# Attention and expert layer on one core: the last batch's table entries one per tile, four result slots, early metadata later, opening in two pieces

## The chip, the cores and the metric

One Trainium2 chip, one of its cores. The metric is the time of one execution on the device in microseconds (us), as the median of several runs. Engines are named as in the profile: PE is TensorE, PEld its weight loads, DVE VectorE, ACT ScalarE, POOL GpSimd, SP SyncE, which issues most of the DMAs.

## What is computed

Four batches of 512 tokens with 256 features pass through a gated cross-attention (16 heads of 64, 512 context rows) and a mixture of 8 experts with two chosen per token:

```python
x = x + tanh(g_xattn) * tanh(gate) * (attention(norm(norm(x)), ctx) @ w_out + b_out)   # softmax over 512 keys
xt = norm(x)                                       # 2048 tokens x 256
logits = xt @ gate_w.T + gate_b;  top_v, top_i = top_k(logits, 2);  w = softmax(top_v)
act = (xt @ w0[e].T + b0[e]) * silu(xt @ w1[e].T + b1[e])      # 512 wide, for the chosen experts e
x = x + tanh(g_ffn) * sum over the two chosen e of w * (act @ w2[e].T + b2[e])
```

## The kernel before

The program of each engine is written out by hand, with semaphores between them; each engine works through its own list in order. `B` = 4 turns, one per batch, hold `PAIRS` = 8 pairs of heads; a pair has two halves (`duo(i, k, half)`) of two score blocks each, so a turn has 32 slots `g`. Products in the attention use operands split in a high and a low part (`q_hi`, `q_lo` and so on) and take three terms each (`split3`).

**A half.** TensorE makes two score blocks. VectorE takes their maxima (`largest`), ScalarE the exponentials, VectorE the reciprocals of the sums (`inverse`), GpSimd multiplies (`normalise`, line 617). One pair later TensorE transposes the probabilities (line 1417, it waits for all four multiplications of the pair), ScalarE and VectorE each copy half of the transposes to SBUF (lines 785 and 1180), and TensorE multiplies with V (line 1406). In between stand the projections of the next pair's K, Q and V through the one bank `proj`, and at written-out places the previous batch's output projection, layer norm, router and routing.

**Opening.** Before turn 0 SyncE issues the loads of x, the context, the three weight matrices and six small tensors (line 439) in this order. VectorE and ScalarE normalise x, make its two transposed chunks `xn`, and split them and the first weights into high and low parts; TensorE makes K and Q of pair 0 (Q in the bank `ops`). Ahead of turn 0 VectorE forms the product of the two gates, `gg`, which needs `ld_small` (all six small loads) and a tanh on ScalarE.

**Turn 0** also prepares the next batch: statistics of x behind half (1, 0), its power function on GpSimd behind slot 7 (`inv_std`), the norm itself on VectorE behind half (2, 0) (`norm_of`, line 936), and its transposes from pair 2 on.

**The last turn** (batch 3) also closes the books for the first three batches. Each token's two choices are entries in a table in DRAM, sorted by expert, in rows of 128. `full_tiles` (8 short VectorE instructions) counts each expert's full tiles, `early_counts` (6) chooses `EARLY` = 16 tiles out of them, `place_early` (4) places them, and `early_rows` (6) forms their table rows. They stand behind halves (6, 0), (7, 0), (7, 1), and behind the first half of the drain. The drain finishes the last pair and the output projection (line 1379) of the last batch.

**Expert stage.** `NT` = 39 tiles of 128 tokens. A tile needs: a gather of its tokens (GpSimd, indirect DMA, line 688), transposes and a split, two products of 512 columns (line 1342), biases and SiLU, transposes of the result, the product down (line 1585), the bias (VectorE, `result`, line 1303), the weight (ScalarE, `weigh`, line 882), and an add into the output in DRAM (GpSimd, indirect DMA, line 697). Results lie in `yw`, two slots by the tile's number; `result(t)` waits until the add of tile t - 2 has landed, and an add is issued only when the one before it has landed. The tiles' biases are loaded per tile (SyncE, lines 417 and 422), released by instructions of the tiles before.

Tiles 0 to 15 hold tokens of batches 0 to 2 alone. Beside them the last batch is routed: router and counts behind tiles 0 to 3, its 8 table entries (scatters from GpSimd, line 629) two each behind the adds of tiles 4 to 7, a request for the remaining tiles' table rows behind the add of tile 8 (`table_rows(1)`, line 637, waits until all entries have landed; the rows land in the buffer of `z3T`). TensorE turns these rows into columns behind tile 9 (`tiles_to_columns(1)`), VectorE stores them behind tile 10 (`put_tiles`, semaphore `tok_ok`). GpSimd waits for them at tile 12, ahead of the gather of tile 16; so does ScalarE. GpSimd's order at tile t is: gather t + 4, add t, then entries or the request.

## Time and profile before

| | |
|---|---|
| median of 3 runs | 849.54 us (848.96 to 853.43) |
| the profiled execution | 851.61 us, its span 849.9 us |
| busy: PE | 784.9 us, 92% of the span |
| DVE, ACT, POOL | 504.6, 428.5, 440.8 us |
| chain that ended last, by engine | PE 60%, DMA 15%, DVE 11%, ACT 6%, issue 5%, POOL 2% |
| adds into the output on that chain | 13% |

All other numbers come from the profiled execution. A timeline row has the start and the length in us, the engine, the line and the instruction, with "xN" for N merged ones; in brackets stand the idle time of its engine just before it and what ended it. The chain of waits is followed back from the last instruction: at each step to what released it, or to the instruction before it on its engine. In the windows "clock" is the mean clock granted to TensorE, 1.00 being 2.4 GHz. "Landing" is the end of a DMA, counted from its issue.

### The profile page before, as it was taken

To read this page: it belongs to the slowest core of one execution; us is meant where nothing else is said; L and a number is where in the kernel's file an instruction comes from. 1 tells how busy PE (TensorE), PEld (TensorE's weight loads), DVE (VectorE), ACT (ScalarE), POOL (GpSimd) and SP (SyncE) were. 2 spreads that over 40 slices of the span, in tenths; PEclk is the share of its full clock that TensorE was granted. 3 is DMA by queue.
4 is the path that set the end of the run, shared out by engine and by line. 5 is a ranking of instruction groups with operands and counts; after the bars stand their busy time and mean duration, and the time that the engine had idled before them with its cause. 6 is when DMAs were issued, how large, how long until landed. Compare 5 with 4: busy or idle time off the path is not lost.

```text
span 849.9 us, 13682 instructions
## 1 busy us (share of the span) xinstructions
PE 784.9 (92%) x4494; PEld 563.5 (66%) x4494; DVE 504.6 (59%) x977; ACT 428.5 (50%) x971; POOL 440.8 (52%) x301
## 2 busy tenths in 40 slices
PE   3989999999999999999999999978999669999993
PEld 2666666676666667675667666644777558888882
DVE  5676666747677665767755567774456325555552
ACT  4666677626567654665764365543143114343331
POOL 5766666536546763563773353572225444454542
PEclk9999999999999999999999999999999979999998
DMA  6422313312300521410041010074996646666762
GB/s 234 163 76 81 131 63 128 120 50 90 109 1 5 164 82 49 139 61 1 0 168 57 25 51 1 1 216 189 364 340 136 123 105 177 174 172 175 192 179 35
DMA packets 42595, 98.32 MB, mean 116 GB/s; under 512 B 6144, under 2 KB 25856, under 8 KB 41632
## 3 DMA queue, kind: packets, MB, share of 16 engines
q1 hardware_dynamic: 32736, 84.31, 28.8%
q0 software_dynamic: 8640, 10.53, 7.7%
q10 hardware_dynamic: 1152, 2.62, 0.9%
q8 instruction: 39, 0.64, 0.3%
q14 instruction: 28, 0.23, 0.1%
HBM read 70.93 MB, written 26.51 MB: 115 GB/s over the span
## 4 chain that ended last, share of the span: by engine, by line
PE 60%; DMA 15%; DVE 11%; ACT 6%; issue 5%; POOL 2%; SPq 1%; POOLq 0%; ACTq 0%; DVEq 0%
PE proj L1342 14%; DMA out_x<-yw,tok_u 13%; PE trans L1417 11%; PE attn_out L1406 10%; PE scores L1427 8%; PE scores L1342 6%; PE proj L1379 6%; ACT prob L777 3%; DVE nmax L1168 3%; PE attn_out L1585 3%; DMA gw<-in_gate_wT 2%; DVE probT L1180 1%; PE scores L1379 1%; PE scores L1577 1%; DVE k_lo L946 1%
## 5 line engine op out<-in xcount | busy, mean ns | idle before, releaser
L617 POOL TENSOR_TENSOR prob<-prob,rsum 128x1024 f32<-128x1024 f32 x128 | 241.8, 1894 | 233.9 <-DVE rsum L1174 232.8
L777 ACT ACTIVATE prob<-scores,nmax 128x512 f32<-128x512 f32 x256 | 174.7, 692 | 149.5 <-DVE nmax L1168 149.5
L1168 DVE TENSOR_REDUCE nmax<-scores 128x2 f32<-128x1024 f32 x128 | 150.4, 1217 | 6.1 <-PE scores L1427 5.4
L1417 PEld LDWEIGHTS trans<-ident,prob 128*128 128x128 f32 x1024 | 113.5, 141 | 60.0 <-issue 42.8
L1417 PE MATMUL trans<-ident,prob 128*128 128x128 f32 x1024 | 138.4, 277 | 8.1 <-ACT probT L785 6.7
L1406 PE MATMUL attn_out<-probT,v_sb 128*64 128x512 f32 x512 | 125.7, 612 | 0.3 <-ACT prob L777 0.3
L1342 PE MATMUL scores<-wu,xT_hi 128*128 x312 | 122.1, 433 | 2.3 <-DVE xT_lo L946 2.3
L697 POOL DMA_INDIRECT out_x<-yw,tok_u x39 | 62.0, 1589 | 114.8 <-DMA out_x<-yw,tok_u 84.6
L1180 DVE COPY probT<-trans 128x512 f32<-128x512 f32 x128 | 88.0, 688 | 54.6 <-PE trans L1417 53.8
L785 ACT COPY probT<-trans 128x512 f32<-128x512 f32 x128 | 76.4, 597 | 38.5 <-PE trans L1417 38.4
L1585 PE MATMUL attn_out<-w,aT 128*128 x312 | 75.7, 386 | 2.9 <-ACT aT L877 2.0
L1342 PEld LDWEIGHTS scores<-wu,xT_hi 128*128 128x128 f32 x312 | 60.1, 193 | 15.5 <-issue 4.0
L1406 PEld LDWEIGHTS attn_out<-probT,v_sb 128*64 128x64 f32 x512 | 31.2, 137 | 58.3 <-issue 56.3
L882 ACT ACTIVATE yw<-yw,tok_w 128x256 f32<-128x256 f32 x39 | 19.9, 509 | 95.0 <-DVE yw L1303 95.0
L1585 PEld LDWEIGHTS attn_out<-w,aT 128*128 128x128 f32 x312 | 56.9, 192 | 10.8 <-issue 4.3
L1342 PE MATMUL scores<-wu,xT_lo 128*128 x156 | 62.2, 399 | 0.0
L1427 PE MATMUL scores<-k_hi,q_hi 64*128 64x512 f32 x256 | 58.0, 449 | 2.2 <-DVE q_lo L954 1.5
L946 DVE TENSOR_TENSOR xT_lo<-trans,xT_hi 128x256 fp32r<-128x256 f32 x39 | 16.5, 424 | 66.3 <-ACT xT_hi L872 66.3
L777 ACT ACTIVATION_READ_ACCUMULATOR prob<-scores,nmax 128x1 f32 x256 | 52.5, 205 | 0.0
L1427 PE MATMUL scores<-k_lo,q_hi 64*128 64x512 f32 x256 | 51.0, 394 | 0.0
L1427 PE MATMUL scores<-k_hi,q_lo 64*128 64x512 f32 x256 | 50.8, 392 | 0.0
L688 POOL DMA_INDIRECT xg<-z_dram,tok_u x39 | 39.9, 1023 | 20.7 <-issue 10.9
(189 smaller groups left out, 1292.8 us busy)
## 6 DMA issues: line engine op xcount, KB each, us to landing
b_up<-in_b_exp SPq DMA_DIRECT2D x35, 512.0 KB, 4.0
wu<-w_parts_dram SPq DMA_DIRECT2D x7, 2048.0 KB, 16.9
part_raw<-in_w_exp SPq DMA_DIRECT2D x16, 512.0 KB, 3.5
w_parts_dram<-part_hi SPq DMA_DIRECT2D x16, 512.0 KB, 3.9
w_parts_dram<-part_raw SPq DMA_DIRECT2D x16, 512.0 KB, 2.6
b_down<-in_b_exp SPq DMA_DIRECT2D x35, 128.0 KB, 3.2
w<-in_w_exp SPq DMA_DIRECT2D x2, 2048.0 KB, 9.9
z<-in_x SPq DMA_DIRECT2D x4, 512.0 KB, 6.6
```

The costliest lines, as they stand in the source:

```text
L617: nc.gpsimd.tensor_tensor(pv, pv, rsum[:, r, :].unsqueeze(2).broadcast_to([P, 2, S]), ALU.mult).then_inc(p_ready, 1)
L697: nc.gpsimd.indirect_dma_start(out=known(acc, t), out_offset=bass.IndirectOffsetOnAxis(ap=tok_u[:, t:t + 1], axis=0), in_=yw[:, j % 2, :], ...
L777: e = nc.scalar.activation(prob[:, g % 8, h, :], sc[:, s % 2, h, :], ACT.Exp, bias=nmax[:, g % 8, h:h + 1], scale=1.0, accum_out=ssum[:, g ...
L785: nc.scalar.copy(probT[:, kc % 2, 0, :], tps[0][:, :]).then_inc(t_evac[0], 1)
L1168: nc.vector.tensor_reduce(nmax[:, g % 8, :], sc[:, s % 2, :, :], axis=AX.X, op=ALU.max, negate=True).then_inc(max_done, 1)
L1180: nc.vector.tensor_copy(probT[:, kc % 2, 1, :], tps[1][:, :]).then_inc(t_evac[1], 1)
L1342: last = nc.tensor.matmul(out, w(c), v(c), start=m == 0, stop=m == len(terms) - 1)
L1379: last = nc.tensor.matmul(y_to, oT[:, j, rows_t], wo[:, j, :], start=j == 0, stop=j == PAIRS - 1)
L1406: last = nc.tensor.matmul(ops[hrows(h), :], v_sb[:, v % 4, kc, hrows(h)], probT[:, kc % 2, h, :], start=kc == 0, stop=kc == QC - 1)
L1417: last = nc.tensor.transpose(tps[h][:, qc * P:(qc + 1) * P], prob[:, v % 2 * SLOTS + qc, h, kc * P:(kc + 1) * P], ident[:, :])
L1427: last = nc.tensor.matmul(sc[:, s % 2, h, :], qv[hrows(h), k % 2, s * P:(s + 1) * P], kv[hrows(h), k % 2, :], start=m == 0, stop=m == len( ...
L1585: last = nc.tensor.matmul(y_ps, aT[:, c, :], flat(w2[:, e, c, :]), start=c == 0, stop=c == H // P - 1)
```

## The change

- **Table entries:** the last batch's 8 scatters go two behind the add of tile 4 and one behind each of the adds of tiles 5 to 10. The request for the remaining rows moves from behind tile 8 to behind tile 10, the columns on TensorE from behind tile 9 to behind tile 12, their storing on VectorE from behind tile 10 to behind tile 12. ScalarE's wait for them moves from tile 12 to tile 14; GpSimd's stays.
- **Results:** four slots, two in `yw` and two in the dead `x_res`; `result(t)` waits for the add of tile t - 4. The third result waits for the last store of x.
- **Metadata:** `full_tiles` and `early_counts` move behind half (7, 1) of the last turn, `place_early` into the drain, ahead of `early_rows`.
- **Opening:** the norm goes ahead of `c_lo`; each chunk of x gets its high and low part by itself; Q of pair 0 is made in two halves of 256 rows, in two banks, and turn 0 starts behind the first.
- **Turn 0:** the power function behind slot 5 instead of 7, the norm behind half (1, 1) instead of (2, 0).

```diff
-EXP_AFTER, OTHERS_AFTER, ENTRIES_AFTER, ROWS_AFTER, COLUMNS_AFTER = 1, 4, 4, 8, 9
+EXP_AFTER, OTHERS_AFTER, ROWS_AFTER, COLUMNS_AFTER = 1, 4, 10, 12
+ENTRIES_AFTER = {4: range(0, 2), 5: range(2, 3), 6: range(3, 4), 7: range(4, 5), 8: range(5, 6), 9: range(6, 7), 10: range(7, 8)}
...
-PJ_FIRST = [("xT", 0), ("xT", 1), ("K",), ("Q",)]
+PJ_FIRST = [("xT", 0), ("xT", 1), ("K",), ("Q", 0), ("Q", 1)]
...
+        q_halves, q_first = (slice(0, S // 2), slice(S // 2, S)), (ops, tps[0])
+        def y_slot(t):
+            return yw[:, t % UNROLL, :] if t % UNROLL < 2 else x_res[:, t % UNROLL - 2, :]
...
-                    if g == (7 if first else 3) and not last_turn:
+                    if g == (5 if first else 3) and not last_turn:
                         inv_std(ln_at(i, 0))
...
-                    in_=yw[:, j % 2, :], in_offset=None, compute_op=ALU.add).then_inc(added, 16)
+                    in_=y_slot(t), in_offset=None, compute_op=ALU.add).then_inc(added, 16)
...
-                if 0 <= t - ENTRIES_AFTER < QC:
-                    put_entries(t - ENTRIES_AFTER)
+                for n in ENTRIES_AFTER.get(t, ()):
+                    put_entries(n // TOPK, [n % TOPK])
                 if t == ROWS_AFTER:
                     table_rows(1)
...
+            act.wait_ge(pj_free, 1)
+            nc.scalar.copy(x_hi[:, 0, :], xn[:, 0, :]).then_inc(x0_hi, 1)
             act.wait_ge(pj_free, 2)
-            nc.scalar.copy(x_hi[:, :, :], xn[:, :, :]).then_inc(bs_hi, 1)
+            nc.scalar.copy(x_hi[:, 1, :], xn[:, 1, :]).then_inc(bs_hi, 1)
...
-            hi_q(3, 0, first_ps[3])
+            for n, rows_q in enumerate(q_halves):
+                act.wait_ge(pj_ready, 4 + n)
+                nc.scalar.mul(q_hi[:, 0, rows_q], q_first[n][:, rows_q], SCALE).then_inc(qhi_done if n else q0_hi, 1)
             act.wait_ge(ld_small, 16 * 6)
             nc.scalar.activation(tg[:, :], gates[:, :], ACT.Tanh).then_inc(tanh_done, 1)
...
-                if t + AHEAD == EARLY:
+                if t + 2 == EARLY:
                     act.wait_ge(tok_ok, 6)
...
             stats_of(0, z)
+            norm_of(0, z, z)
             dve.wait_ge(bs_hi, 1)
             lo(c_lo[:, :, :], ctx_raw[:, :, :], c_hi[:, :, :]).then_inc(bs_done, 1)
-            norm_of(0, z, z)
...
-                if (k, half) == ((2, 0) if first else (1, 0)) and not last_turn:
+                if (k, half) == ((1, 1) if first else (1, 0)) and not last_turn:
                     norm_of(ln_at(i, 0), z, z)
...
-                if last_turn and (k, half) == (6, 0):
+                if last_turn and (k, half) == (7, 1):
                     steps.append(full_tiles())
-                if last_turn and (k, half) == (7, 0):
                     steps.append(early_counts(steps[-1]))
-                if last_turn and (k, half) == (7, 1):
-                    steps.append(place_early(steps[-1]))
...
             for k, half in DRAIN:
                 duo(B, k, half, main=False)
                 if (k, half) == (0, 0):
+                    steps.append(place_early(steps[-1]))
                     steps.append(early_rows(steps[-1]))
...
-                wait(dve, added, t * 16 - 16)
-                nc.vector.tensor_tensor(yw[:, j % 2, :], y_ps, b_down[:, j % 2, :], ALU.add).then_inc(y_read, 1)
+                wait(dve, added, t * 16 - 16 * (UNROLL - 1))
+                if t == 2:
+                    dve.wait_ge(acc_st, 16 + B * 16)
+                nc.vector.tensor_tensor(y_slot(t), y_ps, b_down[:, j % 2, :], ALU.add).then_inc(y_read, 1)
...
-                if t == COLUMNS_AFTER + 1:
+                if t == COLUMNS_AFTER:
                     put_tiles(1, EARLY, NT - EARLY)
...
+            pe.wait_ge(x0_lo, 1)
             pe.wait_ge(bs_done, 2)
             pe.wait_ge(w_first["q"], 1)
-            proj_qk("q", 0, x_hi, x_lo, first_ps[3])
-            wait_pj(len(PJ_FIRST))
+            for bank, rows_q in zip(q_first, q_halves):
+                split3(bank[:, rows_q], lambda c: wh["q"][:, c, 0:P], lambda c: wl["q"][:, c, 0:P],
+                       lambda c: x_hi[:, c, rows_q], lambda c: x_lo[:, c, rows_q]).then_inc(pj_ready, 1)
+            wait_pj(len(PJ_FIRST) - 1)
             pe.wait_ge(const_ok, 12)
             turn(0, first=True)
```

The low part of x and the two low halves of Q on VectorE are split in the same way, and half (0, 1) of turn 0 waits for the second half of Q.

## Rows read from the trace of the kernel before

**Rows 1.** Windows view, expert stage: us, busy of each engine (instructions), clock, DMA

```profile
640.00:720.00 80.00, 64.34 (x299) 51.18 (x298) 33.38 (x76) 23.18 (x47) 39.22 (x33) 0.91 0.56 131
```

**Rows 2.** Chain of waits, opening: start, length, what it stood on

```profile
6.94 14.54 DMA gw<-in_gate_wT
...
22.05 1.23 DVE nmax L1168
```

**Rows 3.** Timeline of TensorE, opening: start, length, instruction, idle before it

```profile
21.18 0.42 PE L1427 MATMUL scores<-k_hi,q_lo 64*128 64x512 f32 x2
```

**Rows 4.** Timeline of VectorE, turn 0

```profile
46.57 0.69 DVE L1180 COPY probT<-trans 128x512 f32<-128x512 f32 x1
...
55.87 2.39 DVE L936 TENSOR_SCALAR z<-z,mv,rstd 128x256 f32<-128x256 f32 x4
```

**Rows 5.** Timeline of GpSimd, turn 0

```profile
44.90 3.74 POOL L617 TENSOR_TENSOR prob<-prob,rsum 128x1024 f32<-128x1024 f32 x2 [4.73 <-DVE rsum L1174]
...
49.58 2.37 POOL L623 TENSOR_TENSOR part_raw<-part_raw,part_hi 128x1024 fp32r<-128x1024 f32 x1
```

**Rows 6.** Timeline of TensorE, turn 0

```profile
61.96 0.39 PE L1342 MATMUL proj<-wv_hi,c_hi 128*128 128x256 f32 x1 [2.12 <-DVE xn L942]
```

**Rows 7.** Timeline of all engines, opening

```profile
12.64 5.62 POOL L606 TENSOR_TENSOR wk_lo<-oT,wk_hi 128x448 fp32r<-128x448 f32 x4 [4.56 <-ACT wk_hi L734]
...
14.52 1.63 DVE L946 TENSOR_TENSOR x_lo<-xn,x_hi 128x1024 fp32r<-128x1024 f32 x1 [0.46 <-ACT x_hi L740]
```

**Rows 8.** Timeline of VectorE, last turn

```profile
551.23 0.17 DVE L1112 CAST n_i<-counts 128x8 int32<-128x8 f32 x1
...
555.18 2.36 DVE L1168 TENSOR_REDUCE nmax<-scores 128x2 f32<-128x1024 f32 x2
...
568.39 2.28 DVE L1122 TENSOR_SCALAR n_f<-scan 128x8 f32<-128x8 f32 x1
...
571.72 2.35 DVE L1168 TENSOR_REDUCE nmax<-scores 128x2 f32<-128x1024 f32 x2
```

**Rows 9.** Timeline of GpSimd, last turn

```profile
558.17 1.89 POOL L617 TENSOR_TENSOR prob<-prob,rsum 128x1024 f32<-128x1024 f32 x1 [1.64 <-DVE rsum L1174]
...
566.88 3.75 POOL L617 TENSOR_TENSOR prob<-prob,rsum 128x1024 f32<-128x1024 f32 x2
574.70 3.74 POOL L617 TENSOR_TENSOR prob<-prob,rsum 128x1024 f32<-128x1024 f32 x2 [4.07 <-DVE rsum L1174]
```

**Rows 10.** Timeline of TensorE, drain and output projection

```profile
579.68 1.09 PE L1417 MATMUL trans<-ident,prob 128*128 128x128 f32 x8
...
589.41 3.69 PE L1379 MATMUL scores<-wo,oT 128*128 128x256 f32 x16 [0.77 <-ACT oT L791]
```

**Rows 11.** Timeline of TensorE, expert stage

```profile
686.56 0.70 PE L1544 MATMUL scores<-ident,z3T 128*128 128x128 f32 x2 [8.94 <-DMA z3T<-table_dram,tile_u]
...
694.76 0.58 PE L1342 MATMUL scores<-wu,xT_hi 128*128 x1
...
705.09 0.59 PE L1342 MATMUL scores<-wu,xT_hi 128*128 x1
```

**Rows 12.** Chain of waits, expert stage (the table's rows pass through z3T)

```profile
654.45 8.39 DMA out_x<-yw,tok_u
...
671.16 0.73 issue
671.89 7.90 DMA out_x<-yw,tok_u
...
682.48 4.04 DMA z3T<-table_dram,tile_u
```

**Rows 13.** Tile view of the output: issue to landing of all adds

```profile
DMA to landing us min/median/max: 3.6/4.4/12.3
```

**Rows 14.** DMA view, 600 to 700 us: issues, median us from issue to landing

```profile
table_dram<-entry,row_u POOLq DMA_INDIRECT x8, 5.7
```

**Rows 15.** Timeline of SyncE's queue, expert stage

```profile
672.96 0.34 SPq L417 DMA_DIRECT2D b_up<-in_b_exp  x1
```

More of the change, by code:

```diff
@@ L881, in weigh @@
                 w = tok_w[:, t:t + 1]
-                nc.scalar.activation(yw[:, j, :], yw[:, j, :], ACT.Copy, scale=w).then_inc(yw_done, 1)
+                nc.scalar.activation(y_slot(t), y_slot(t), ACT.Copy, scale=w).then_inc(yw_done, 1)
             act.wait_ge(tok_ok, 3)
@@ L1484, in duo @@
                 ahead = main and half == 0 and not (last_turn and k == PAIRS - 1)
-                if main and half == 0:
+                if main and half == 0 and not (first and k == 0):
                     pe.wait_ge(pj_free, pj_at(i, k - 1, ("Q",)) + 1 if k else pj_before(i) - (0 if first else 1))
@@ L1488, in duo @@
                     pe.wait_ge(w_rest["v"], 2 * DC)
+                if main and first and (k, half) == (0, 1):
+                    wait_pj(len(PJ_FIRST))
                 if main:
```

13 lines of the change are left out of this document (10 added, 3 removed).

## The prediction, made before the changed kernel ran

> **What bounds the kernel now.** I read the stage windows first, then the chain of waits, then the timelines of single engines where that chain leaves TensorE. In the four attention turns the chain runs along TensorE nearly without a break, so a VectorE or GpSimd instruction counts only where the chain goes over it. That is so in four places, and the change touches all four. (1) In the opening, up to 22 us, the chain is a DMA of small tensors. (2) Early in turn 0 it goes over a layer norm on VectorE. (3) In the last turn it goes over short bookkeeping instructions on VectorE (the "early metadata"). (4) In the expert stage between 640 and 720 us it goes over the scatter-adds into the output and the table's rows; there TensorE is busy 64.34 of 80 us at a mean clock of 0.91 [rows 1], and this stretch has the most idle time to win. After it TensorE takes a tile per 5.16 us up to the end, with the adds close behind, so what is won before comes through to the end.
>
> **Opening (x and Q in two pieces): 0 us.** The first reduction over scores starts at 22.05. It stands on VectorE behind the product of the gates, which needs all six small loads; the last was issued at 6.94 and landed 14.54 later, at 21.48 [rows 2]. The scores that it reduces were done at 21.18 + 0.42 = 21.60 [rows 3]. Splitting makes them earlier, perhaps by a microsecond, but the loads, their order and the wait stay, so the reduction still starts at about 22.05. The smaller instructions add perhaps ten issues, all ahead of the same wait. Cover: 0.45 us now, more after; without that wait the gain would be about 1 us. Bounds -0.3 to +0.4.
>
> **Turn 0 (norm one half-pair earlier, its power function at slot 5): 0 us, between -1.3 and +1.2.** Now the norm of the next batch takes VectorE 2.39 us from 55.87 [rows 4], delays the reductions behind it, and TensorE later waits 2.12 us for xn [rows 6]. After the change it comes up when VectorE has finished the copy at 46.57 + 0.69 = 47.26 [rows 4]. Its input rstd is no problem: GpSimd is idle for 4.73 us before 44.90 and does the power there. But GpSimd then runs two multiplications without a gap from 44.90 to 48.64, and now directly behind them the part subtraction of 2.37 us (which starts at 49.58 today) [rows 5]. The norm contends with them. If it gets its turn between two of them it runs from 48.6 to 49.8, the next reductions start 2.2 us late, the Q projection behind them waits about 1 us, and the 2.12 us wait goes: net +1.2. If it is kept out until about 51.0 the reductions, which start within 0.3 us of the copy's end today, start 4.7 us late, the Q projection waits 3.6 us, and the later reduction, no longer behind the norm, still starts 1.2 us later than now: net -1.3. Both happen in this trace: a subtraction on VectorE at 14.52 ended at 16.15 in the middle of four unbroken GpSimd instructions [rows 7]; a small scale-and-shift instruction of VectorE at 568.39 took 2.28 us, until 570.67, across the boundary of two multiplications that ran from 566.88 to 570.63 [rows 8, 9]. One row each way, so I take the middle, 0, and keep both ends.
> The Trainium skill (SBUF — State Buffer, section "SBUF: two separate sides") says that whichever of the two engines starts first gets the shared port pair for its whole instruction and the other blocks. By that rule a waiting norm would go ahead of a subtraction that comes up later, which the row at 14.52 bears out and the row at 568.39 does not.
>
> **Last turn and drain (metadata behind the last maxima): -5.0 us.** Two pieces leave the path. From 551.23 to 555.18 the full-tile counts hold up a reduction: 3.95 us. From 568.39 to 571.72 the early counts hold up the last ones: 3.33 us [rows 8]. That is 7.3 us together, but not all of it comes through.
> GpSimd is next. Its multiplications have two table scatters between them, and today it waited 1.64 us ahead of the one at 558.17, from 556.53 on [rows 9]. With the first piece gone it runs back to back, so the fourth multiplication of that pair, on which the transposes wait, ends 1.6 us earlier, at 562.9, not 3.95 earlier. From there nothing else delays the copies (their exponentials are done): half a set of transposes, its copy, the second set and the first scores take about 3.2 us, so the last two reductions start at 566.1 instead of 571.72. Two reductions (2.4), the last exponentials (2.6), a reciprocal (0.2) and the last multiplication (1.9) give its end at 573.2 instead of 574.70 + 3.74 = 578.44 [rows 9]. The transposes of the last pair follow at 573.2 instead of 579.68 [rows 10]: 6.5 us.
> Then the moved work costs something. The 8 + 6 instructions now stand on VectorE behind the last maxima and the copy that ends at 572.0. They are of the kind that waits for GpSimd (the row at 568.39), so they start at 573.2. Five of them took 571.72 - 570.67 = 1.05 [rows 8], so 14 take 2.9, until 576.1. VectorE's copy of the first transposes, wanted at 574.1, is 2 us late; about 0.5 of that goes into waits that are there today, 1.5 is lost. The placing (4 instructions) and the row computation (6) now run in the drain, 2.1 us beside TensorE's products and transposes; the table's first request, behind them, still comes earlier than today and is wanted only after the first output product. So the output projection starts at about 584.4 instead of 589.41 [rows 10]. Bounds: +6.5 if the 14 hide, +3.3 if all of the 2.9 and a slow-clock stretch behind it show. What follows up to tile 4 (expert weights, biases, store) is issued by events of this stretch and moves with it.
>
> **Expert stage (entries one per tile, four result slots, rows asked for after tile 10, columns after tile 12): -2.6 us, between -9.9 and +8.1.** Times here are in today's trace; the 5.0 comes on top.
> Today: TensorE stops for 8.94 us before 686.56, because the table's rows, requested at 682.48, land 4.04 later [rows 11, 12]. The tile behind it is long: from 686.56 to the next tile's first product at 694.76 are 8.20 us (column transposes and a slow clock), and two further tiles reach 705.09, 5.16 each [rows 11]. So the tile after that starts at 710.25. The rows were late because adds go one after the other: with two scatters beside an add it took 8.39 us (the first) to 7.90 (the last of three) from issue to landing [rows 12], plus about 0.75 (0.73 in the row) to the next add; over all 39 adds the median is 4.4 [rows 13]. VectorE stood behind them with two slots, and with it TensorE's gathers.
> The four slots take VectorE's wait away. They don't shorten the queue of adds: each still waits for the one before it. After the change tile 4 has two scatters and tiles 5 to 10 one each, and the request waits for the last of them. So rows land at 654.45 (issue of tile 5's add, unchanged [rows 12]) + five add cycles up to tile 10's + 1.9 (the add's issue and the gap behind it) + 5.7 (landing of a scatter, median of the eight [rows 14]) + 0.3 (gap) + 4.04. The price of an add with one scatter isn't in the trace. Lower end: the median add, 4.4, a cycle of 5.15. Upper end: as with two, 7.9, a cycle of 8.65, the first 9.15. In the middle it would be 6.9. I take 6.2 (an add of 5.45), below it, since part of the excess is something else: in each of these adds the bias load of 512 KB is issued about 1.07 us after the add (672.96 after 671.89 [rows 12, 15]), because one landing releases the next add and, through VectorE's result, the bias load; with four slots the two come apart. The first cycle still has two scatters ahead of it: 8.25. That gives 654.45 + 8.25 + 4 x 6.2 + 11.95 = 699.45, and the tile after the long one starts 8.20 later, at 707.65 instead of 710.25: -2.6. With 5.15 all along the rows land at 692.15, giving -9.9; with 8.65 and 9.15 at 710.15, giving +8.1.
> So the stop doesn't go; it moves to behind tile 12 and has three more tiles of cover. TensorE would reach it at 692 to 693 (a wait of about 7 us, on rows; a gather held up by a scatter costs it 1 to 2 us a tile on the way). What is queued on GpSimd behind the request (gather 15, add 11) has time, and gather 16, which needs the new columns, is issued within 1 us of them and is wanted a tile later. From there the adds have caught up and the pace is 5.16 again. The third result's new wait, for the last store of x, is covered: that store is issued before the first tile's products.
>
> **Sum.** 0 + 0 - 5.0 - 2.6 = -7.6. The profiled execution took 851.61 us (span 849.9) and so would take 844.0; the median of the runs is 849.54, 2.1 below it, and my forecast for the median is 841.9.
>
> **Rivals.** A: the scatters are cheap. An add with one takes hardly more than 4.4; the adds keep pace, the stop shrinks to about 5 us. Expert stage -9.9, sum -14.9: 834.6. For it: the median add has a gather beside it and lands in 4.4. Against: all three adds with scatters around them took far more. B: the spread scatters cost as much as two did, so each add from 5 to 10 holds the queue for 8.65 and the request, now two tiles later and behind the last scatter, leaves later than today. Expert stage +8.1, sum +3.1: 852.6, slower. It turns to a loss from a cycle of about 8.1 on. For it: the adds of 7.90 and 8.39 us; against: they had twice the scatters and a bias load on top. C: the last turn gives little, because the 14 instructions meet the last copies and TensorE drops to its low clock while it waits: +3.3 at most there, and with the norm kept out (-1.3) the sum is -4.6: 844.9. D: the norm of turn 0 gets its turn between two GpSimd instructions, as the subtraction at 14.52 did: 1.2 more, 840.7. (The Trainium skill's rule, above, would have it so.) That the change doesn't do what it says: the opening's part, as above, is my case already.
>
> **How the numbers follow.** Forecast, a cycle of 5.8 to 7: 0.30. D, the same with a better turn 0: 0.20. A: 0.22. C: 0.15. B: 0.13. The range from A to short of B holds 8 in 10: 834.5 to 849. What a measurement here can tell from no change is about 0.5%, 4.2 us. Faster by more: A, nearly all of the forecast and D, half of C: 0.76. Within: the rest and most of B: 0.19. Slower by more: B with slower scatters or a turn 0 that loses: 0.05.
>
> **What would show it.** Opening: the first reduction still at about 22.05 behind the gates. Turn 0: the length of the norm at 47 us (2.5 or near 5). Last turn: reductions directly behind the copies at 551.3, the last transposes near 573 and a VectorE copy that waits for small instructions; output projection near 584. Expert stage: no VectorE wait for adds; one stop of TensorE behind tile 12 of 5 to 8 us, for the table's rows; adds of 5 to 6 us with one scatter. I am wrong if that stop is gone, if an add with one scatter takes over 7 us, or if the scores of the opening are what the first reduction waits for.

## The result, and the profile after

The changed kernel takes 843.82 us (median of 20 runs, 839.6 to 851.18); the kernel before, run beside it, 850.82 (median of 20). The ratio is 0.9933, 95% interval 0.9907 to 0.996, so between 3.4 and 7.9 us faster. (The medians are over all runs; the ratio, here and in the table below, leaves out those over 1.5% above the fastest of their kernel.) The forecast was 841.9 with a range of 834.5 to 849: the time and its sign came out. The profiled execution took 843.53 us (span 841.8) where the working gave 844.0. Three of the four terms of that sum are another matter.

Five instants cut both profiles into the same stretches: the first reduction, the row numbers of turn 1 and of the last turn (VectorE, a conversion to whole numbers), the first output product of the drain, the request for the table's rows. Three of them stand in [rows 2, 10, 12]. First come the other two of the kernel before (timeline of VectorE), then all five of the changed kernel (timelines of VectorE, TensorE and GpSimd, one block each).

```profile
256.55 0.17 DVE L1062 CAST row_u<-row_f 128x8 uint32<-128x8 f32 x1
...
543.66 0.17 DVE L1062 CAST row_u<-row_f 128x8 uint32<-128x8 f32 x1
```

```profile
22.06 2.36 DVE L1186 TENSOR_REDUCE nmax<-scores 128x2 f32<-128x1024 f32 x2
...
259.61 0.17 DVE L1080 CAST row_u<-row_f 128x8 uint32<-128x8 f32 x1
...
546.68 0.17 DVE L1080 CAST row_u<-row_f 128x8 uint32<-128x8 f32 x1
```

```profile
589.06 3.69 PE L1397 MATMUL scores<-wo,oT 128*128 128x256 f32 x16 [0.77 <-ACT oT L801]
```

```profile
692.22 1.00 POOL L645 DMA_INDIRECT z3T<-table_dram,tile_u  x1 [4.11 <-DMA table_dram<-entry,row_u]
```

The span is 8.1 us shorter: 0.0 up to the first reduction; turn 0 and 1 are 3.05 longer (237.55 after 234.50); the middle turns the same (287.07 after 287.11); the last turn and drain 3.37 shorter (42.38 after 45.75); the expert stage 7.75 shorter (252.74 after 260.49). The sum of these closes, but it compares two single executions, and the experiments will show that neither the 3.05 nor the 7.75 is the change's doing alone.

**Opening.** The timeline of TensorE, then that of VectorE, in the changed kernel:

```profile
17.36 0.55 PE L1360 MATMUL attn_out<-x_hi,wq_hi 128*128 128x256 f32 x1 [3.45 <-DVE x_lo L958]
...
21.21 0.63 PE L1445 MATMUL scores<-k_hi,q_lo 64*128 64x512 f32 x2
```

```profile
14.18 3.08 DVE L958 TENSOR_TENSOR x_lo<-xn,x_hi 128x512 fp32r<-128x512 f32 x2
...
21.16 0.86 DVE L999 TENSOR_TENSOR gg<-tg 128x1 f32<-128x1 f32 x1
```

The two low parts of x take 3.08 us together where the one took 1.63 [rows 7]: each waits its own turn among GpSimd's subtractions. So the Q projection starts later, after 3.45 us of waiting and at the low clock (a product of 256 columns every 0.21 us, where one at 65 us takes 0.12), and the first scores are done at 21.84, not earlier than the 21.60 of before [rows 3]. The reduction still follows the product of the gates by 0.04 us (21.16 + 0.86 = 22.02).

But it is not the loads alone that hold this product. Timelines of ScalarE and GpSimd of the changed kernel:

```profile
20.86 0.20 ACT L868 ACTIVATE tg<-gates 128x3 f32<-128x3 f32 x1 [0.18 <-DMA gw<-in_gate_wT]
```

```profile
20.88 1.13 POOL L614 TENSOR_TENSOR wq_lo<-oT,wq_hi 128x448 fp32r<-128x448 f32 x1
```

The small loads have landed by 20.86 here, 0.6 us earlier than the 21.48 of [rows 2]; over all fourteen profiles of this document the tanh behind them starts at 20.85 to 22.04, with the two pieces of x or without. The product starts at 21.16 and ends only when GpSimd's subtraction has ended, at 22.01. In all fourteen it ends 0.01 to 0.02 us behind the end of such a subtraction, and so takes 0.17 to 1.03 us.

**Turn 0.** Timelines of VectorE, GpSimd and TensorE of the changed kernel:

```profile
47.30 4.66 DVE L948 TENSOR_SCALAR z<-z,mv,rstd 128x256 f32<-128x256 f32 x4
51.99 2.35 DVE L1186 TENSOR_REDUCE nmax<-scores 128x2 f32<-128x1024 f32 x2
```

```profile
45.03 3.75 POOL L625 TENSOR_TENSOR prob<-prob,rsum 128x1024 f32<-128x1024 f32 x2 [1.79 <-DVE rsum L1192]
48.74 2.42 POOL L631 TENSOR_TENSOR part_raw<-part_raw,part_hi 128x1024 fp32r<-128x1024 f32 x1
```

```profile
55.95 0.50 PE L1360 MATMUL proj<-x_hi,wq_hi 128*128 128x512 f32 x1 [3.50 <-DVE k_lo L958]
...
57.55 1.95 PE L1435 MATMUL trans<-ident,prob 128*128 128x128 f32 x8
59.43 0.79 PE L1445 MATMUL scores<-k_hi,q_hi 64*128 64x512 f32 x2
```

The norm of 4.66 us consists of four instructions. The first two by themselves:

```profile
47.30 1.63 DVE L948 TENSOR_SCALAR z<-z,mv,rstd 128x256 f32<-128x256 f32 x1
...
48.85 2.46 DVE L948 TENSOR_SCALAR z<-z,mv,rstd 128x256 f32<-128x256 f32 x1
```

The first ends at 48.93, 0.15 us behind the end of the second multiplication (45.03 + 3.75 = 48.78): it got its turn between two GpSimd instructions. The second came up at 48.85, when the subtraction was already running, and ends at 51.31, 0.15 us behind that. The other two follow at once, and the norm ends at 51.96. TensorE waits 3.50 us, and behind the wait it works for some 3.5 us at the lower of its two clocks (1.2 instead of 2.4 GHz): eight transposes in 1.95 us, where they take 1.09 at the high one [rows 10]. The wait for xn [rows 6] is gone. Windows view (stretch, its length, busy time of each engine, then granted clock, DMA share, GB/s):

```profile
55.00:60.00 5.00, 4.05 (x16) 3.12 (x18) 2.67 (x6) 4.39 (x10) 3.73 (x3) 0.73 0.29 98
```

It is 0.73 on average over these 5 us.

**Last turn and drain.** Timelines of TensorE and VectorE:

```profile
565.90 3.73 PE L1435 MATMUL trans<-ident,prob 128*128 128x128 f32 x16 [2.27 <-POOL prob L625]
...
581.26 0.66 PE L1435 MATMUL trans<-ident,prob 128*128 128x128 f32 x4 [1.41 <-DVE probT L1198]
```

```profile
554.32 2.35 DVE L1186 TENSOR_REDUCE nmax<-scores 128x2 f32<-128x1024 f32 x2
...
576.36 1.48 DVE L1130 CAST n_i<-counts 128x8 int32<-128x8 f32 x1
...
580.31 0.17 DVE L1145 TENSOR_SCALAR jump<-n_f 128x8 f32<-128x8 f32 x1
580.52 0.69 DVE L1198 COPY probT<-trans 128x512 f32<-128x512 f32 x1
```

The reduction stands directly behind the copy (553.64 + 0.68 = 554.32), as forecast. The first of the moved instructions waits for GpSimd; the 14 end at 580.48, the copy behind them is late, and TensorE waits 1.41 us for it.

**Expert stage.** The window of [rows 1] is now TensorE busy 69.71 of 80 us. Windows view, then TensorE's two long waits:

```profile
640.00:720.00 80.00, 69.71 (x327) 55.93 (x327) 37.91 (x83) 24.65 (x49) 43.99 (x35) 0.94 0.63 144
```

```profile
660.93 0.69 PE L1577 MATMUL trans<-ident,xg 128*128 128x128 f32 x2 [5.90 <-DMA xg<-z_dram,tok_u]
...
695.89 0.70 PE L1567 MATMUL scores<-ident,z3T 128*128 128x128 f32 x2 [2.72 <-DMA z3T<-table_dram,tile_u]
```

One stop for the table's rows is left behind tile 12, 2.72 us, but a stop of 5.90 us for gathered rows has come up behind the entries of tiles 4 and 5. (The same schedule has that stop at 4.91, 5.57 and 6.83 us in the profiles of e4, e9 and e8 below, and in that of e1 no such stop of 1 us or more.)

### The profile page after: what moved, and what is told of

Same layout as the page of the kernel before. It is cut to its first block, busy times and chain, and to the rows that moved or that the text cites. A ratio compares the mean times of both kernels' runs of the same rounds, so it can differ in the third digit from the quotient of the medians.

```text
span 841.8 us, 13697 instructions
## 1 busy us (share of the span) xinstructions
PE 783.6 (93%) x4500; PEld 564.6 (67%) x4500; DVE 504.9 (60%) x979; ACT 429.7 (51%) x973; POOL 441.7 (52%) x301
## 4 chain that ended last, share of the span: by engine, by line
PE 67%; DVE 11%; DMA 7%; ACT 5%; issue 4%; POOL 4%; SPq 0%; ACTq 0%; POOLq 0%; DVEq 0%
PE proj L1360 14%; PE trans L1435 12%; PE attn_out L1424 10%; PE scores L1360 8%; PE scores L1445 8%; PE proj L1397 6%; PE attn_out L1608 5%; ACT prob L787 3%; DVE nmax L1186 3%; DMA out_x<-yw,tok_u 3%; POOL prob L625 2%; DMA b_down<-in_b_exp 2%; DVE probT L1198 1%; PE scores L1600 1%; PE scores L1397 1%
## 5 line engine op out<-in xcount | busy, mean ns | idle before, releaser
L1435 PEld LDWEIGHTS trans<-ident,prob 128*128 128x128 f32 x1024 | 115.2, 143 | 57.8 <-issue 41.5
L1435 PE MATMUL trans<-ident,prob 128*128 128x128 f32 x1024 | 140.4, 280 | 6.2 <-POOL prob L625 3.7
L705 POOL DMA_INDIRECT out_x<-yw,tok_u x20 | 32.1, 1603 | 60.0 <-DMA out_x<-yw,tok_u 22.1
L705 POOL DMA_INDIRECT out_x<-x_res,tok_u x19 | 30.1, 1583 | 42.0 <-DMA out_x<-yw,tok_u 23.1
```

Source lines behind the costliest of these rows:

```text
L705: nc.gpsimd.indirect_dma_start(out=known(acc, t), out_offset=bass.IndirectOffsetOnAxis(ap=tok_u[:, t:t + 1], axis=0), in_=y_slot(t), in_of ...
L1435: last = nc.tensor.transpose(tps[h][:, qc * P:(qc + 1) * P], prob[:, v % 2 * SLOTS + qc, h, kc * P:(kc + 1) * P], ident[:, :])
```

## The experiments

One table holds what the profiles of all kernels showed, in the stretches above, in us; the last column is the ratio of the timed runs to the kernel before. a: first reduction; b: from there to the row numbers of turn 1; c: row numbers of the last turn to the first output product; d: from there to the row request; e: row request to the end of the span. The middle turns are 287.06 to 287.17 in all fourteen, so the rows of the table can be compared; a stretch repeats to a tenth where no clock and no indirect DMA comes in.

| kernel | a | b | c | d | e | ratio, 95% interval |
|---|---|---|---|---|---|---|
| before | 22.05 | 234.50 | 45.75 | 93.07 | 167.42 | |
| changed | 22.06 | 237.55 | 42.38 | 103.16 | 149.58 | 0.9933 (0.9907 to 0.996) |
| e1 norm back | 22.71 | 236.10 | 42.39 | 97.85 | 151.74 | 0.9913 (0.9877 to 0.995) |
| e2 metadata only | 22.49 | 236.05 | 41.18 | 85.10 | 166.92 | 0.9887 (0.9832 to 0.9942) |
| e3 slots only | 22.23 | 234.57 | 46.59 | 90.81 | 167.12 | 0.9972 (0.9941 to 1.0003) |
| e4 expert stage only | 22.86 | 236.01 | 45.93 | 105.34 | 150.05 | 0.9942 (0.991 to 0.9974) |
| e5 before again | 22.57 | 236.05 | 45.97 | 86.47 | 168.17 | 1.003 (0.9983 to 1.0077) |
| e6 opening only | 22.31 | 236.10 | 45.91 | 92.86 | 167.97 | 1.0041 (0.9995 to 1.0087) |
| e7 gather first | 22.61 | 235.99 | 41.20 | 107.27 | 151.80 | 0.9951 (0.9919 to 0.9983) |
| e8 no opening, no early norm | 22.78 | 234.48 | 41.21 | 106.12 | 150.48 | 0.9898 (0.9832 to 0.9964) |
| e9 part later | 22.71 | 233.92 | 42.67 | 106.48 | 150.97 | 0.9918 (0.9881 to 0.9955) |
| e10 columns after 13 | 23.16 | 236.04 | 41.19 | 101.17 | 154.31 | 0.993 (0.9893 to 0.9968) |
| e11 rows after 9 | 22.84 | 236.05 | 42.37 | 100.30 | 155.72 | 0.9897 (0.9848 to 0.9946) |
| e12 metadata again | 21.89 | 234.53 | 42.36 | 90.74 | 166.71 | 0.9924 (0.9882 to 0.9967) |

**The spread of one arrangement (e5).** No edit.

> The kernel before, unchanged, for the spread between executions of one arrangement. Theory (the add cycle is no property of the arrangement: the same two scatters per tile gave cycles of 9.16, 8.28 and 8.68 us in the profile of before and 5.86, 6.21 and 7.08 in the kernel with the metadata alone moved): the three cycles from tile 5's add to tile 8's come out anywhere between 5.8 and 9.2, at least one of them more than 1 us away from its value in the first profile; the wait of 2.12 us for xn in turn 0 is there again, with or without a stretch at the low clock behind it (1.5 to 2 us). Rival (the arrangement sets the cycles and moving the metadata changed them): 8.3 to 9.2 again, and rows at 686 to 689. Ratio 1.000.

The three cycles were 6.24, 6.93 and 8.24 us, the first two 2.92 and 1.35 away from their first values. Timeline of GpSimd, e5:

```profile
654.85 2.01 POOL L697 DMA_INDIRECT out_x<-yw,tok_u  x1 [0.30 <-issue]
661.09 1.62 POOL L697 DMA_INDIRECT out_x<-yw,tok_u  x1 [0.38 <-issue]
668.02 1.61 POOL L697 DMA_INDIRECT out_x<-yw,tok_u  x1 [1.47 <-DMA out_x<-yw,tok_u]
676.26 1.66 POOL L697 DMA_INDIRECT out_x<-yw,tok_u  x1 [2.79 <-DMA out_x<-yw,tok_u]
678.23 1.00 POOL L637 DMA_INDIRECT z3T<-table_dram,tile_u  x1 [0.30 <-issue]
```

So the stage that the prediction was priced against was one draw, and a slow one. It lasted 260.49 us (d + e) in the first profile, 254.64 here, and over the five profiles with the old schedule (before, e2, e5, e6, e12) 252.0 to 260.8, mean 257.1. The theory holds. Turn 0 shows the other draw, under e1.

**Turn 0 (e1, e9, e6).** e1 puts the norm back:

```diff
-                    if g == (5 if first else 3) and not last_turn:
+                    if g == (7 if first else 3) and not last_turn:
-                if (k, half) == ((1, 1) if first else (1, 0)) and not last_turn:
+                if (k, half) == ((2, 0) if first else (1, 0)) and not last_turn:
```

> The changed kernel with the norm of turn 0 back behind the half-pair (2,0) and its power function back at slot 7; all else as changed. Theory (the norm is kept out by two GpSimd multiplications and the part subtraction behind them, and TensorE pays for it): the norm takes 2.4 us again, at about 56; the reductions of (2,0) start at about 47.5 instead of 51.99; the V projection after it, at 65.05 in the changed kernel, starts at 62 to 62.5; everything behind is 3.0 us earlier, so the span is 838.8 and the ratio to the kernel before 0.990. Rival (the 3 us come from the opening's two pieces or are taken back by later waits): the V projection still starts at 64 or later, or the output projection still at about 589, and the ratio stays at 0.993.

The norm takes 2.70 us at 56.22 and TensorE waits 2.12 us for xn. But stretch b fell by 1.45 us only, not 3.0. Timeline of TensorE, e1:

```profile
62.62 0.39 PE L1360 MATMUL proj<-wv_hi,c_hi 128*128 128x256 f32 x1 [2.12 <-DVE xn L954]
...
63.56 0.41 PE L1360 MATMUL proj<-wv_hi,c_lo 128*128 128x256 f32 x1
...
64.62 1.91 PE L1435 MATMUL trans<-ident,prob 128*128 128x128 f32 x8
```

Here the clock fell behind the 2.12 us wait. In the first profile of before it had not. Of the twelve profiles with the norm at its old place it falls there in eight (b = 235.99 to 236.10) and not in four (234.48 to 234.57): 1.5 us by chance, with the same wait in front. Against these the earlier norm cost 1.5 us or 3.05, not 3.0 in every case. The timed ratio, 0.9913, lies below that of the changed kernel, but the intervals overlap.

e9 keeps the norm early and takes away the GpSimd subtraction behind the two multiplications. It belongs to a unit of work on weight parts that moves as a whole from pair 1 to pair 6, with ScalarE's high part and the loads and stores of it:

```diff
-CHUNK_UNITS = ([(0, k) for k in (1, 2, 3, 4, 5, 7)] + ...
+CHUNK_UNITS = ([(0, k) for k in (2, 3, 4, 5, 6, 7)] + ...
```

> The changed kernel with one edit: the part subtraction that GpSimd did behind slot 7 of turn 0 (directly behind its two multiplications) is done behind slot 27 (head pair 6) instead, so that GpSimd is idle from about 48.8. The norm stays at (1,1). Theory (the norm is kept out as long as GpSimd runs without a gap): the norm of 4.66 us from 47.3 now ends about 2.0 to 2.4 us sooner, a length of 2.3 to 2.9; the reductions of (2,0) start at about 49.8 instead of 51.99, TensorE's wait of 3.50 us falls to 1 to 1.5, and from the first reduction to the end of the second batch's row numbers are 1.5 to 2.4 us less than the 237.55 us of the changed kernel: 235.2 to 236. Rival (the norm waits for something else, its statistics or its power): still 4.5 us or more, 237.5. Ratio to before 0.991 by the theory, 0.993 by the rival.

Timelines of VectorE, GpSimd and TensorE, e9:

```profile
47.80 2.60 DVE L948 TENSOR_SCALAR z<-z,mv,rstd 128x256 f32<-128x256 f32 x4
50.43 2.36 DVE L1186 TENSOR_REDUCE nmax<-scores 128x2 f32<-128x1024 f32 x2
```

```profile
45.53 3.75 POOL L625 TENSOR_TENSOR prob<-prob,rsum 128x1024 f32<-128x1024 f32 x2 [1.79 <-DVE rsum L1192]
54.49 1.89 POOL L625 TENSOR_TENSOR prob<-prob,rsum 128x1024 f32<-128x1024 f32 x1 [5.21 <-DVE rsum L1192]
```

```profile
54.40 0.50 PE L1360 MATMUL proj<-x_hi,wq_hi 128*128 128x512 f32 x1 [1.46 <-DVE k_lo L958]
```

The norm takes 2.60 instead of 4.66 and ends 1.1 us after GpSimd falls idle; TensorE waits 1.46, no fall of the clock follows, and b is 233.92, the lowest of all and below the range expected. That the subtraction held up the norm is shown: the norm now stands behind one GpSimd instruction, the multiplication that runs when it comes up, and not behind two. This earlier norm gains 0.6 to 2.2 us over its old place, in one profile; the timed ratio, 0.9918, can't tell theory from rival.

The Trainium skill (SBUF — State Buffer, section "SBUF: two separate sides") has the shared port pair, where a VectorE instruction needs it, go to whichever of the two engines starts first, for that one's whole instruction. The changed kernel's rows agree, one instruction at a time: the norm's first went ahead at 48.78 and its second waited for the subtraction. The row at 568.39 [rows 8] does not agree: that instruction stayed out across the boundary of two multiplications. It does so in all five profiles in which it meets that boundary (before, e3, e4, e5, e6). What sets the two cases apart is open.

e6 has the opening's part alone (x and Q in two pieces, the norm ahead of the context's low part).

> The kernel before with only the opening's part (x and Q in two pieces, the norm ahead of the context's low part). Forecast of the prediction: 0, the first reduction at about 22.05 behind the product of the gates. What the changed kernel's trace says: 0 by chance, since the Q projection starts at 17.4 with the second low part of x late and runs at the low clock, so that the first scores end at 21.84 instead of 21.60 and are what the reduction waits for. Both: ratio 1.000, within 0.003. Rival (the longer waits ahead of the Q projection bring the low clock into turn 0 and cost 1 to 2 us there): end of the V projection's wait at 63 or later, ratio 1.002.

The first reduction starts at 22.31; over nine profiles without the two pieces it starts at 21.89 to 23.16 (mean 22.54), over five with them at 22.06 to 22.71 (mean 22.48). On the path it is 0. The timed ratio rather speaks for a small loss than a gain, but takes in 1.

**Last turn (e2, e12).** Both have the metadata moved and nothing else:

```diff
-                if last_turn and (k, half) == (6, 0):
+                if last_turn and (k, half) == (7, 1):
                     steps.append(full_tiles())
-                if last_turn and (k, half) == (7, 0):
                     steps.append(early_counts(steps[-1]))
-                if last_turn and (k, half) == (7, 1):
-                    steps.append(place_early(steps[-1]))
...
                 if (k, half) == (0, 0):
+                    steps.append(place_early(steps[-1]))
```

> The kernel before with only the early metadata moved: full-tile counts and early counts behind the last maxima, the placing into the drain. Forecast of the prediction: the output projection starts at 584.4 instead of 589.41 (5.0 us). What the changed kernel's trace says: there the projection started only 0.35 us earlier with turn 0 about 3.0 us later, so this part gives 3.3 us: 586.1, ratio 0.996. The fourth multiplication of the pair then ends at 562.9, the transposes behind it run at the low clock, and the last multiplication ends near 574.8 instead of 573.2. Rival (all of the loss in the changed kernel is turn 0, none of it here): 584.4 and ratio 0.994.

> The kernel before with only the metadata moved, once more: its ratio of 0.9887 was lower than its trace explains, 4.8 us at the start of the output projection and an expert stage that came out short (252.0 us, where four profiles of that arrangement of the stage lie between 252.0 and 260.8). Theory (the stage's length is chance and its mean 257): from the last row numbers of the turns to the output projection 41.2 us, or 42.4 with a low clock, against 45.9; ratio 0.994 to 0.995. Rival (moving the metadata also shortens the expert stage): again 252 to 253 and 0.989.

Stretch c is 41.18 in e2 and 42.36 in e12. Timeline of TensorE, first e2, then e12:

```profile
564.81 1.09 PE L1421 MATMUL trans<-ident,prob 128*128 128x128 f32 x8 [2.26 <-POOL prob L623]
566.14 1.20 PE L1421 MATMUL trans<-ident,prob 128*128 128x128 f32 x8 [0.24 <-ACT probT L791]
```

```profile
562.71 3.30 PE L1421 MATMUL trans<-ident,prob 128*128 128x128 f32 x16 [2.25 <-POOL prob L623]
```

The same wait of 2.25 us stands ahead of both; the clock fell behind it in one and not in the other. Over the nine profiles with the metadata moved c is 41.2 in four and 42.4 to 42.7 in five, against 45.75 to 46.59 (mean 46.03) in the five without. So the part gains 4.8 us, or about 3.6 where the clock falls. Counted from the same row numbers on the axis of before, e2's transposes start at 562.87 (forecast 562.9 for the multiplication that they wait for) and its output product at 584.84 (584.4). The stretch as one window in before, e2 and e12:

```profile
543.66:589.41 45.75, 38.25 (x211) 21.12 (x210) 29.34 (x55) 21.23 (x51) 24.00 (x17) 0.93 0.50 153
...
545.60:586.78 41.18, 35.38 (x211) 19.67 (x210) 25.23 (x55) 21.60 (x51) 24.04 (x17) 1.00 0.58 170
...
543.49:585.85 42.36, 36.82 (x212) 20.76 (x210) 25.23 (x55) 21.60 (x51) 24.05 (x17) 0.96 0.57 165
```

In before, the waits on the old path are followed by the low clock too (0.93 on average, where e2 has 1.00). Of the 4.57 us between before and e2, 2.87 are TensorE's busy time over the same 211 matrix instructions, and 1.70 its idle time. So a good part of the gain shows up as clock that came back, for which the forecast has no term; its instants come out all the same, as it followed them along VectorE, ScalarE and GpSimd.

For e12 both theories missed: the stage lasted 257.45, as the theory had it, while the ratio of 0.9924 lies between the two values. Both timed ratios are lower than the 4 us of stretch c explain (0.995), though the interval of e12 takes that in; that moving the metadata also shortens the expert stage is neither shown nor excluded. What the two runs do show is that the metadata alone comes out no slower than the whole change (0.9887 and 0.9924 against 0.9933, with overlapping intervals).

**Expert stage (e4, e3, e8).** e4 has all four edits of the stage and no other; e3 only the slots (the result and its weighting in one of four places; VectorE's result waits for the add of four tiles back instead of two):

```diff
-                wait(dve, added, t * 16 - 16)
-                nc.vector.tensor_tensor(yw[:, j % 2, :], y_ps, ...
+                wait(dve, added, t * 16 - 16 * (UNROLL - 1))
+                nc.vector.tensor_tensor(y_slot(t), y_ps, ...
```

> The kernel before with the whole of the expert stage's part (four slots, one entry per tile, rows after tile 10, columns after tile 12), the rest as before. Forecast of the prediction: add cycles of 8.25 and then 6.2, rows land at 699.45, the tile behind the long one starts at 707.65 instead of 710.25: -2.6 us, ratio 0.997. What the changed kernel's trace says: five cycles of 5.9 on average, rows about 3 us earlier than that, one TensorE wait of about 6 us for gathered rows behind the two entries of tile 4 and one of under 3 for the table's rows: the tile behind the long one at about 703.5, -6.5 us, ratio 0.992. Rival (the scatters cost as much as two did): rows at 710, ratio 1.009.

> The kernel before with only the four result slots (two in x's residual tile); entries two per tile, table rows after tile 8 and columns as before. Theory (each add waits for the one before it, so slots alone only move the stop): VectorE no longer waits for adds, TensorE reaches the column transposes up to 5.8 us earlier (its waits of 2.03 and 3.78 us for gathered rows may shrink), but the rows land at about 686 as now and the stop grows from 8.94 to as much as 14 us: no change, ratio 0.998 to 1.001. If the bias loads, no longer released with the adds, stop slowing them, the rows land 1 to 3 us earlier: 0.997. Rival (VectorE's wait for a slot was the bound): the tile behind the long one starts at about 704 instead of 710.25, ratio 0.993.

e4: 255.39 us from the output product to the end, ratio 0.9942, so 2.2 to 7.6 us by its interval; it lies between forecast and the changed kernel's trace. e3: 257.93, ratio 0.9972, no change, as expected; its rows' stop is 6.62, where the theory had it grow to as much as 14, since TensorE waits 5.06 us for gathered rows ahead of it. The slots alone don't shorten the queue.

The table says more than either. From the row request to the end (e) the old schedule takes 166.7 to 168.2 us in six profiles and the new one 149.6 to 151.7 in five (changed, e1, e4, e8, e9). Nearly all the spread of the stage is in d, the chain of adds ahead of the request: mean 89.6 over before, e2, e5, e6 and e12, 103.8 with the new schedule (with two more adds and the landing of the last entry ahead of the request). The request is 14.1 us later, what follows it 16.9 shorter, and the stage 2.7 us shorter on average (257.1 to 254.4), with 252.0 to 260.8 and 249.6 to 257.5 as the spreads. With spreads of 8 us five profiles each don't show a difference of 2.7; that the part gains at all is shown by the timed runs of e4.

e8 leaves the opening's part and the early norm out.

> The kernel before with the metadata moved and the whole of the expert stage's part, without the opening's part and without the earlier norm. Theory (the parts add up, each by its own stage): the metadata's 3 us at the start of the output projection and the 5 us of the expert stage, ratio 0.990 to 0.991, the same as with the opening's part (0.9913). Rival (the metadata alone already does it, 0.9887, and the expert stage's part adds nothing to it or takes some back): 0.989 or the expert stage as long as with the metadata alone, 252 us from the output projection to the end.

Ratio 0.9898: the two left-out parts bring nothing that shows. The stage was 256.60 long in its profile, not 252; but e12, with the metadata alone, has 257.45, so that sign decides nothing. By time the theory (0.990 to 0.991) and the rival (0.989) both fit: that the expert stage's part adds to the metadata's is not shown, as 0.9898 lies between e2 and e12.

**What the stop turns into (e7, e10, e11).** e7, with e1's norm, issues each gather ahead of the entries:

```diff
                 gather(t + AHEAD, (t + AHEAD) % UNROLL)
-                add(t, t % UNROLL)
-                if t == min(ENTRIES_AFTER): ... (entries of t, rows)
+                if t - 1 == min(ENTRIES_AFTER): ... (entries of t - 1, rows)
+                add(t, t % UNROLL)
```

> The changed kernel with the norm of turn 0 back at (2,0), and in the expert stage each tile's gather issued ahead of the entries instead of behind them (the entries of tile t go out between the next gather and the next add; the row request stays behind the last of them). Theory (the 5.90 us for which TensorE waited for gathered rows in the changed kernel are a gather queued behind two scatters): that wait shrinks by the 2.6 us of the two issues or more, to under 3, the longest wait of the stage is that for the table's rows, and the span is 1 to 3 us below that with the norm back alone (837.9): ratio 0.988. Rival (the gather is late because the transfers share the queue, not because of the issue order): the wait stays at 5 us or moves to the adds; ratio 0.991.

TensorE's wait for gathered rows is 3.12 where the changed kernel had 5.90, but e1, which differs in this order alone, had none of 1 us or more. The next add cycle is 9.17 and a further wait of 1.29 comes up; the request leaves 107.27 us after the output product, the latest of all, and the ratio is 0.9951. The gain that the theory expected didn't come: the timed runs show none from this order, and the intervals of e1 and e7 overlap.

e10 is e8 with `COLUMNS_AFTER = 13`; e11 is e8 with two entries behind tiles 4 and 5, one behind 6 to 9, and `ROWS_AFTER = 9`.

> The metadata moved and the whole of the expert stage's part (no opening, no earlier norm), and the columns after tile 13 instead of tile 12. Theory (from the row request on the rest of the stage is fixed work, 149.6 to 151.7 us in four profiles with columns after tile 12, and the stop of 2.7 to 6.8 us in it can be covered by one more tile of 5.16 us): request to end 146 to 148, the stop under 2 us, ratio 0.985 to 0.987 where the same kernel with columns after tile 12 gave 0.990. Rival (tile 16's gather, which can only be issued behind the columns, becomes the stop): a TensorE wait of 3 to 5 us for gathered rows a tile later, request to end 150 to 152, ratio 0.990 or more.

> The metadata moved and the whole of the expert stage's part (no opening, no earlier norm), but two entries behind each of tiles 4 and 5, one behind each of tiles 6 to 9, and the rows asked for after tile 9. Theory (each added scatter lengthens one add cycle by about 1.9 us, 7.7 with two against 5.8 with one on average over four profiles each, so one tile less is worth more than one more scatter costs): the request leaves about 3.9 us earlier, 99 us behind the start of the output projection instead of 103, the stop shrinks by as much as it has left (2.7 to 6.8), ratio 0.986 to 0.988. Rival (a scatter costs as much as a cycle, so it is their number that counts and not their place): request at 102 to 104, ratio 0.990.

Both requests left earlier than the mean of 103.8 (101.17 and 100.30), and in both TensorE no longer waits for the table's rows. Yet e rose to 154.31 and 155.72. Timelines of TensorE and of GpSimd, e11:

```profile
694.85 0.44 PE L1561 MATMUL trans<-ident,xg 128*128 128x128 f32 x2 [4.34 <-DMA xg<-z_dram,tok_u]
...
699.21 0.39 PE L1551 MATMUL scores<-ident,z3T 128*128 128x128 f32 x2
```

```profile
688.68 0.99 POOL L644 DMA_INDIRECT z3T<-table_dram,tile_u  x1 [4.43 <-DMA table_dram<-entry,row_u]
689.98 0.98 POOL L695 DMA_INDIRECT xg<-z_dram,tok_u  x1 [0.30 <-issue]
```

The next gather is queued on GpSimd behind the request, which waits 4.43 us for the last scatter to land; the gather leaves at 689.98 and TensorE stops 4.34 us for it, one tile ahead of the columns. e10 shows the same (3.72 us at 693.32) and then the rival's wait for tile 16's rows, 1.90 us at 703.89. So in these two profiles the stop was not taken away but handed on, to an instruction behind the same wait. The stage as a whole, 255.48 and 256.02, is within the spread. The ratios, 0.993 and 0.9897, can't be told from e8's 0.9898. That the request behind the gather would do better was not tried.

## Why the prediction was right, and where it wasn't

- **The sum** held as a number, in part by luck (843.53 for 844.0 in the profiled execution, 843.82 for 841.9 in the median), by terms that missed in opposite directions. In the profiles: 0.0 (forecast 0), +3.05 (0), -3.37 (-5.0), -7.75 (-2.6). With the means of the table: 0, +2.0 (237.55 against a mean of 235.54 over twelve), -4.15, -2.7, together -4.9 where the timed runs give -5.7 (3.4 to 7.9).
- **Opening, 0: right in size, by another wait.** The reduction stays 0.04 us behind the gates, but the loads that were to hold them had landed by 20.86; GpSimd's subtraction, which the forecast left out, held them to 22.02. That both kernels come out at 22.05 is chance. The other step that missed is "Splitting makes them earlier": two pieces meet GpSimd's subtractions twice, and the scores were 0.24 us later.
- **Turn 0, 0 between -1.3 and +1.2: wrong, and outside its bounds.** The times of the lower end came: the norm ends at 51.96 (forecast 51.0), TensorE waits 3.50 (forecast 3.6). The mechanism did not: the forecast took the norm for one piece that is let in or kept out. It is four, of which one was let in at the boundary, and the next stood behind the subtraction. "The later reduction still starts 1.2 us later" was mis-sized: it starts at 61.03 instead of 58.29 (behind the norm of [rows 4]), 2.74 later. What was left out is the clock, which fell behind the wait. The loss is 1.5 to 3.05, by the one profile of this arrangement. Taking the middle between two rows, of one VectorE instruction each, was the choice that failed. Rival D came for one instruction of four; e9 shows what the whole takes.
- **Last turn, -5.0: right mechanism, mis-sized by the clock.** It is -4.8 with a high clock and -3.6 with a low one, inside the bounds of 3.3 to 6.5. The reduction behind the copy, the 14 instructions behind the last multiplication and the 1.5 us lost on the first copy (measured 1.41) came as worked out, and e2's instants lie within 0.5 us of the forecast's; the low clock was only in the lower bound, and that the kernel before has it in the same stretch (0.93) was not counted.
- **Expert stage, -2.6: inside what the runs allow, by compensation.** The timed runs of e4 give 2.2 to 7.6 us; the 2.7 between the means is less than their spread can show. The add cycles came out at 7.2 for the first (forecast 8.25; tile 5 to 6, mean of five profiles) and 5.9 for the others (6.2; tiles 6 to 10). With two scatters beside them, priced at 8.3 to 9.2 from one profile, the mean over five profiles is 7.8. So the stage of before (260.49, mean 257.1) was overpriced by as much as its successor (257.9 forecast, mean 254.4). The stop behind tile 12 is there, 2.7 to 6.8 us (5 to 8 forecast). "A gather held up by a scatter costs it 1 to 2 us a tile" missed: it was one stop of 5.90, and in e1 none.
- **Rivals.** A needed cycles of 5.15 and a stop of 5 us all along; cycles of 4.6 to 4.7 occur, but next to ones of 7.4. B did not come. C's mechanism (14 instructions in the way, the low clock, the norm held up) is what turn 0 and the last turn did, and its 844.9 is nearer to the median (843.82) than the forecast of 841.9; turn 0 cost more than C had it, and in the profiled execution the expert stage gave more.

## What to carry to other kernels

Price a change against the spread of a stage, not against one profile of it: the stage of chained indirect transfers here differed by up to 8.8 us between profiles of the same schedule, while the middle turns repeated to a tenth; cutting the span at named instants tells the two apart. Before work is moved onto VectorE beside GpSimd, or split there, count its instructions: each can stand behind a GpSimd instruction of its own. So the norm of four instructions took 3.3 us more than beside an idle GpSimd (4.66 and 1.38), and the low part of x 1.45 us more in two pieces than in one. A wait on an in-order queue holds all that is issued behind it; here a request that left earlier handed its stop on to the next instruction in that queue.

## What the runs showed of the hardware

- The same TensorE wait is followed by the low clock in some executions and not in others: behind 2.12 us in eight of twelve profiles, behind 2.25 us in five of nine; each fall cost 1.2 to 1.5 us.
- Four small VectorE instructions (1.38 us in the opening, beside an idle GpSimd) took 4.66 us beside a GpSimd multiplication and a subtraction without a gap, and 2.60 us beside the multiplication alone. Each of them that waited ended 0.15 us behind the GpSimd instruction that it met. One other instruction stayed out across a boundary between two multiplications, in five of five profiles.
- An add with two scatters beside it took a cycle of 5.8 to 9.8 us, with one 4.6 to 8.1, without any change in what was issued.
